# A state-space mixer whose decay rows are broadcast from memory and scanned two tiles at a time, and a top-3 expert combine moved from GpSimd to VectorE

## The diff under test

Mixer. TensorE transposes all decays once, ScalarE copies them into `decT`, and SyncE stores them to DRAM and reads them back, spread over the partitions, for two tiles at a time into three buffers. VectorE scans the `LB` rows of two tiles and both heads in one instruction, restarting at row boundaries (`ident4`, `first`), and the `EB` rows in another. The two heads' states lie on 128 partitions, and so the state update, `CE` and `ST` become one instruction of 128 x 128. The last conv tap, with the bias, is done by ScalarE out of PSUM. On TensorE the matmuls that don't need the state are issued ahead of the wait for it.

Experts. The combine of batch 0 (three gathered rows by weight, summed) goes from GpSimd to VectorE, in eight pieces beside the loop. The unrolled rounds go from 4 to 7, and a shift of 18 steps keeps the older work of `beside` at the same tiles.

```diff
@@ constants
+DECS = 3
+WIN = P + 1
@@ SyncE, mixer
+            def load_decays(m):
+                i = m % DECS
+                if m >= DECS:
+                    last = PAIR * (m - DECS) + PAIR
+                    sp.wait_ge(s_Bw, last)
+                    sp.wait_ge(s_CE, last)
+                    sp.wait_ge(s_upd, last + 1)
+                rows = dec_rows[m * PAIR * HEADS:(m + 1) * PAIR * HEADS, :]
+                sp.dma_start(LB[i].rearrange("p c h t -> p (c h t)"),
+                             rows.rearrange("(o r) t -> o (r t)", o=1).broadcast_to([P, PAIR * HEADS * WIN])).then_inc(s_dec[i], 16)
+                for h in range(HEADS):
+                    sp.dma_start(EB[i][h * NS:(h + 1) * NS, :, :],
+                                 rows.rearrange("(c h) t -> h c t", h=HEADS)[h:h + 1].broadcast_to([NS, PAIR, WIN])).then_inc(s_dec[i], 16)
+
+            sp.wait_ge(s_dce, 2)
+            sp.dma_start(dec_rows, decT[:, :]).then_inc(s_dcw, 16)
+            sp.wait_ge(s_dcw, 16)
+            for m in range(DECS):
+                load_decays(m)
@@ GpSimd, mixer
-            def make_diag(k):
-                if k >= 2:
-                    pool.wait_ge(s_dec, k - 1)
-                dk = decay[:, bass.ds(2 * k, 2)]
-                pool.tensor_tensor(diag[k % 2][:, :, :], ident[:, :].unsqueeze(1).broadcast_to([P, HEADS, P]),
-                                   dk.unsqueeze(2).broadcast_to([P, HEADS, P]), ALU.mult).then_inc(s_diag, 1)
             def decayed_c(k):
...
-                pool.tensor_tensor(CE[k % 2][:, :, :], c.unsqueeze(1).broadcast_to([NS, HEADS, P]),
-                                   EB[k % 2][:, :, :], ALU.mult).then_inc(s_CE, 1)
+                pool.tensor_tensor(CE[k % 2], C0[g % 2][:, (k % GT) * P:(k % GT + 1) * P],
+                                   EB[m % DECS][:, k % PAIR, 0:P], ALU.mult).then_inc(s_CE, 1)
@@ GpSimd, experts
-                if h == 0:
-                    pool.wait_ge(s_rg0, 16 * TOPK * BT)
-                    for i in range(BT // PAIR):
-                        r = RG[:, i * PAIR * TOPK * D:(i + 1) * PAIR * TOPK * D].rearrange("p (c d) -> p c d", d=D)
-                        w = tw[:, i * PAIR * TOPK:(i + 1) * PAIR * TOPK]
-                        pool.tensor_tensor(r, r, w.unsqueeze(2).broadcast_to([P, PAIR * TOPK, D]), ALU.mult).then_inc(s_cmb0, 1)
...
-                            pool.tensor_tensor(a, r[:, :, 0, :] if k == 1 else a, r[:, :, k, :], ALU.add).then_inc(s_cmb0, 1)
@@ VectorE, mixer
             def conv(g, j):
...
-                for k in range(TAPS):
+                for k in range(TAPS - 1):
                     i = xin[j][:, (g % BG) * GW + k:(g % BG) * GW + k + GW]
-                    w = wm("conv_w", 4 * j + k, 4 * j + k + 1)
-                    if k == 0:
-                        v.tensor_scalar(o, i, w, wm("conv_b", j, j + 1), ALU.mult, ALU.add).then_inc(s_conv, 1)
...
+            def decays(m):
+                i = m % DECS
+                v.wait_ge(s_dec[i], 48 * (m // DECS + 1))
+                lb = LB[i].rearrange("p c h t -> p (c h t)")
+                eb = EB[i].rearrange("p c t -> p (c t)")
+                v.tensor_tensor_scan(lb, lb, ident4[:, :], 0.0, ALU.mult, ALU.add).then_inc(s_L, 1)
+                v.tensor_tensor_scan(eb, eb, first[:, :], 0.0, ALU.mult, ALU.add).then_inc(s_E, 1)
+
             def front(k):
...
-                for h in range(HEADS):
-                    v.tensor_tensor_scan(LB[q][:, h, :], dec[:, h, :], ident[:, :], 0.0, ALU.mult, ALU.add).then_inc(s_L, 1)
...
-                for h in range(HEADS):
-                    v.tensor_tensor_scan(EB[q][:, h, :], dec[0:NS, h, :], zeros[0:NS, :].broadcast_to([NS, P]),
-                                         1.0, ALU.mult, ALU.add).then_inc(s_E, 1)
...
             def back(k):
...
-                for h in range(HEADS):
-                    a, z = h * P, (h + 1) * P
-                    v.scalar_tensor_tensor(ST[1 - q][:, a:z], ST[q][:, a:z], EB[q][:, h, P - 1:P],
-                                           SP[0:NS, a:z], ALU.mult, ALU.add).then_inc(s_upd, 1)
+                v.scalar_tensor_tensor(ST[1 - q], ST[q], EB[m % DECS][:, k % PAIR, P:WIN],
+                                       SP[:, 0:P], ALU.mult, ALU.add).then_inc(s_upd, 1)
...
-            v.memset(ST[0][:, 0:P], 0.0).then_inc(s_upd, 1)
-            v.memset(ST[0][:, P:DI], 0.0).then_inc(s_upd, 1)
+            v.memset(ST[0], 0.0).then_inc(s_upd, 1)
+            decays(0)
             for j in range(3):
                 conv(0, j)
             front(0)
+            decays(1)
...
                 back(k)
+                if k % PAIR == 1 and k // PAIR + 2 < TILES // PAIR:
+                    decays(k // PAIR + 2)
@@ VectorE, beside the expert loop (sums was there for batch 1, after the loop)
-        BESIDE = 4
+        BESIDE = 7
+        SHIFT = 18
...
+            SUMS = {1: 0, 2: 1, 3: 2, 5: 3, 9: 4, 12: 5, 16: 6, 20: 7}
             def beside(m):
-                if m == 0:
-                    v.wait_ge(s_cmb0, TOPK * BT // PAIR)
+                if m in SUMS:
+                    sums(SUMS[m])
+                m -= SHIFT
                 if m < 4:
-                    group_stats(A, 0, m)
-                elif m == 4:
+                    return
+                if m == 4:
                     ask_for_root(0)
@@ ScalarE, evict_in
-                    act.copy(xin[CB[j]][:, c:c + GW], src).then_inc(s_ev, 1)
+                    act.copy(xin[CB[j]][:, c:c + GW], src)
+                    if g >= 2:
+                        act.wait_ge(s_xc, 3 * (g - 2) + j + 1)
+                    w = 4 * CB[j] + TAPS - 1
+                    act.activation(cv[g % 2][CB[j]], src, ACT.Identity, scale=wm("conv_w", w, w + 1),
+                                   bias=wm("conv_b", CB[j], CB[j] + 1)).then_inc(s_ev, 1)
@@ TensorE, front and back
-                pe.wait_ge(s_diag, k + 1)
                 if k >= 2:
                     pe.wait_ge(s_Bw, k - 1)
-                pe.matmul(FR[q][:, 0:256], ones[:, :], diag[q][:, :, :].rearrange("p h t -> p (h t)"),
-                          start=True, stop=True).then_inc(s_dec, 1)
...
+                for h in range(HEADS):
+                    pe.matmul(YP[h][:, tok], XT[q][:, h * P:(h + 1) * P], MB[q][:, h, :], start=True, stop=False)
+                pe.wait_ge(s_Bw, k + 1)
+                if k >= 1:
+                    pe.wait_ge(s_upd, k + 1)
+                for h in range(HEADS):
+                    pe.matmul(SP[h * NS:(h + 1) * NS, 0:P], BW[q][:, h, :], XT[q][:, h * P:(h + 1) * P], start=True, stop=True)
                 pe.wait_ge(s_CE, k + 1)
-                pe.wait_ge(s_upd, 2 * k + 2)
+                pe.wait_ge(s_upd, k + 1)
                 for h in range(HEADS):
-                    a, z = h * P, (h + 1) * P
-                    pe.matmul(YP[h][:, tok], XT[q][:, a:z], MB[q][:, h, :], start=True, stop=False)
-                    pe.matmul(YP[h][:, tok], ST[q][:, a:z], CE[q][:, h, :], start=False, stop=True)
-                pe.wait_ge(s_Bw, k + 1)
-                for h in range(HEADS):
-                    a, z = h * P, (h + 1) * P
-                    i = pe.matmul(SP[0:NS, a:z], BW[q][:, h, :], XT[q][:, a:z], start=True, stop=True)
+                    n = slice(h * NS, (h + 1) * NS)
+                    i = pe.matmul(YP[h][:, tok], ST[q][n, :], CE[q][n, :], start=False, stop=True)
                 i.then_inc(s_S, 1)
```

More of the change, by code:

```diff
@@ L84, in build @@
         ones = sb("ones", [P, P])
+        first = sb("first", [P, PAIR * WIN])
+        ident4 = sb("ident4", [P, PAIR * HEADS * WIN])
         zeros = sb("zeros", [P, 1])
@@ L100, in build @@
         dt3 = sb("dt3", [P, NT])
-        decay = sb("decay", [P, 2 * TILES])
+        decay = sb("decay", [P, 2 * TILES + 2])
         negA = sb("negA", [P, 2])
+        decT = sb("decT", [2 * TILES, WIN])
+        dec_rows = nc.dram_tensor("dec_rows", [2 * TILES, WIN], F32, kind="Internal").ap()
         lru_c = sb("lru_c", [P, 1])
@@ L134, in carve3 @@
             return carve(a * b)[0:rows, :].rearrange("p (a b) -> p a b", a=a)
[L136 to L139, removed]
+        C0 = [carve(GW) for _ in range(2)]
+        LB = [carve(PAIR * HEADS * WIN).rearrange("p (c h t) -> p c h t", c=PAIR, h=HEADS) for _ in range(DECS)]
+        EB = [carve3(PAIR, WIN) for _ in range(DECS)]
         MB = [carve3(HEADS, P) for _ in range(2)]
         BW = [carve3(HEADS, NS) for _ in range(2)]
-        CE = [carve3(HEADS, P, NS) for _ in range(2)]
+        CE = [carve(P) for _ in range(2)]
         XT = [carve(DI) for _ in range(2)]
-        ST = [carve(DI)[0:NS, :] for _ in range(2)]
+        ST = [carve(P) for _ in range(2)]
         WU = F[:, 0:E * HID]
@@ L284, in build @@
         s_c0 = sem("s_c0")
-        s_diag = sem("s_diag")
-        s_dec = sem("s_dec")
+        s_dct = sem("s_dct")
+        s_dce = sem("s_dce")
+        s_dcw = sem("s_dcw")
+        s_dec = [sem(f"s_dec{i}") for i in range(DECS)]
```

(109 more changed lines are left out.)

34 lines of the change are left out of this document (8 added, 26 removed).

## What the kernel has to compute

```python
# layer 1, the mixer: in-projection, causal conv of 4 taps, silu, then a recurrence over 2048 tokens
xBC = silu(conv(xBC) + conv_b)                  # 384 channels: x 256 (2 heads x 128), B 64, C 64
def step(state, inp):                           # state: 2 heads x 128 x 64
    x_t, dt_t, B_t, C_t = inp
    decay = exp(dt_t * A)                       # one number for each token and head
    state = decay * state + B_t * x_t
    y_t = einsum('bhpn,bhn->bhp', state, C_t)
    return state, y_t
y = rmsnorm(ys + D * x_s) * sigmoid(z); out = y @ out_w.T
# layer 2, experts: each token goes to 3 of 12 experts
topw, sel = top_k(x @ Wg, 3); topw = softmax(topw)
y = einsum('bse,ebsd->bsd', cw, gelu(x @ Wup[e] + bup) @ Wdown[e] + bdown)
# layer 3: a gated linear recurrence; layer 4: attention and ffn on the 64 best tokens of each batch
```

## The kernel as it stood

| | before |
|---|---|
| median of 3 runs (lowest to highest) | 934.76 us (930.15 to 951.66) |
| profiled execution: time, span | 930.3 us, 928.4 us |
| TensorE busy, share of the span | 574.9 us, 62% |
| VectorE busy | 547.1 us, 59% |
| ScalarE busy | 361.5 us, 39% |
| GpSimd busy | 348.9 us, 38% |

### Profiler output for the unedited kernel

One profiled execution on the slowest core, in us unless ns is written; L12 is line 12 of the kernel. 1 busy time (PEld: TensorE's weight loads), 2 busy tenths in 40 slices (PEclk: granted clock), 3 DMA queues, 4 the chain that ended last, 5 costly groups with the idle time before them and its releaser, 6 DMA issues.

```text
span 928.4 us, 15274 instructions
## 1 busy us (share of the span) xinstructions
PE 574.9 (62%) x3366; PEld 461.6 (50%) x3367; DVE 547.1 (59%) x1582; ACT 361.5 (39%) x966; POOL 348.9 (38%) x359
## 2 busy tenths in 40 slices
PE   2777988887888705099999999768711003010063
PEld 2634655555556604099999999668601001010042
DVE  3177688889573463344444444446179279998541
ACT  5431232224344343055555555448651027322022
POOL 1033444344362167777300377820088712100000
PEclk9995599999587755589999999979865557555565
DMA  9500000000000521133322244211011201021000
GB/s 325 205 6 6 7 7 1 7 6 7 1 6 1 218 93 54 57 118 114 96 62 68 82 119 115 65 33 50 21 37 38 53 9 46 25 65 46 3 1 3
DMA packets 61904, 52.79 MB, mean 57 GB/s; under 512 B 7908, under 2 KB 50948, under 8 KB 61860
## 3 DMA queue, kind: packets, MB, share of 16 engines
q1 hardware_dynamic: 38340, 31.69, 10.6%
q0 software_dynamic: 6240, 12.73, 4.7%
q10 hardware_dynamic: 17280, 7.87, 3.0%
HBM read 24.91 MB, written 26.28 MB: 55 GB/s over the span
## 4 chain that ended last, share of the span: by engine, by line
PE 21%; POOL 19%; issue 12%; DVE 12%; ACT 2%; DMA 2%; ACTq 0%; DVEq 0%; POOLq 0%; SPq 0%
POOL F L615 11%; PE PB L1751 8%; PE PB L1764 8%; POOL slots_x L605 5%; DVE st L681 1%; DVE F L1127 1%; POOL F L624 1%; DVE A L737 1%; POOL A L630 1%; ACT A L1307 1%; PE PB L1742 1%; DVE F L1161 1%; DVE X L741 1%; DVE v L1202 1%; DVE i L1206 1%
## 5 line engine op out<-in xcount | busy, mean ns | idle before, releaser
L1472 ACT ACTIVATE HB<-PB,bup 128x128 f32<-128x128 f32 x480 | 136.7, 370 | 111.3 <-PE PB L1751 52.3
L615 POOL DMA_INDIRECT F<-slots_y,posu x96 | 103.9, 1083 | 163.6 <-DMA slots_y<-YT 135.0
L1751 PE MATMUL PB<-XGT,WUB 128*128 128x128 f32 x960 | 133.3, 283 | 16.7 <-DVE WUB L1032 16.3
L1764 PE MATMUL PB<-F,HB 128*128 x960 | 134.7, 284 | 0.1
L1751 PEld LDWEIGHTS PB<-XGT,WUB 128*128 128x128 f32 x960 | 120.2, 197 | 20.7 <-DVE WUB L1032 19.2
L1764 PEld LDWEIGHTS PB<-F,HB 128*128 128x128 f32 x960 | 118.6, 194 | 4.4 <-issue 3.1
L605 POOL DMA_INDIRECT slots_x<-A,posu x96 | 95.6, 996 | 44.8 <-issue 29.0
L1032 DVE COPY WUB<-F 128x512 f32 x120 | 55.5, 462 | 67.8 <-PE PB L1751 48.8
L1042 DVE TENSOR_TENSOR YT<-PB,bdown 128x128 f32<-128x128 f32 x120 | 35.0, 291 | 71.1 <-PE PB L1764 63.8
L1594 PE MATMUL PB<-ident,A 128*128 128x128 f32 x64 | 16.3, 412 | 96.6 <-ACT A L1307 96.6
L811 DVE SCALAR_TENSOR_TENSOR F<-F,WM 128x512 f32<-128x512 f32 x72 | 69.6, 967 | 2.6
(11 more groups left out here) (292 smaller groups left out, 1185.8 us busy)
## 6 DMA issues: line engine op xcount, KB each, us to landing
slots_x<-zt SPq DMA_DIRECT2D x2, 3840.0 KB, 20.3
XG<-slots_x SPq DMA_DIRECT2D x120, 64.0 KB
slots_y<-YT ACTq DMA_DIRECT2D x120, 64.0 KB
F<-wup SPq DMA_DIRECT2D x4, 768.0 KB, 9.4
F<-wdown SPq DMA_DIRECT2D x4, 768.0 KB, 10.9
X<-u SPq DMA_DIRECT2D x8, 256.0 KB, 5.2
x_scratch<-X SPq DMA_DIRECT2D x2, 1024.0 KB, 5.1
out<-A SPq DMA_DIRECT2D x8, 256.0 KB, 2.3
```

The source lines that it names most:

```text
L615: pool.indirect_dma_start(RG[:, (t * TOPK + k) * D:(t * TOPK + k + 1) * D], None, slots_y[0:(h + 1) * HT_ * P, :], bass.IndirectOffsetOnAx ...
L1472: m = act.activation(HB[i % 3][:, c * P:(c + 1) * P], PB[2 + i % 3][:, c * P:(c + 1) * P], ACT.Gelu, bias=bup[:, bass.ds(e * HC + c, 1)])
L1751: m = pe.matmul(PB[2 + i % 3][:, c * P:(c + 1) * P], WUB[i % 2][:, c * P:(c + 1) * P], XGT[i % 2][:, :], start=True, stop=True)
L1764: m = pe.matmul(b, HB[i % 3][:, c * P:(c + 1) * P], WD[:, bass.ds(e * HID + c * D, D)], start=(c == 0), stop=(c == HC - 1))
```

## Expected

TensorE and VectorE were taken to limit the mixer in turn. The mixer's 32 us (37 less about 5 at the start) and the expert loop's 8 to 9 gave 41 us: 935 to 894 us, 868 to 914 in 8 of 10 cases.

## Measured

New time over old: 0.9722, so faster.

| | before | after |
|---|---|---|
| median | 935.5 us (930.15 to 951.66, 4 runs) | 903.07 us (896.95 to 910.19, 4 runs) |
| ratio, 95% interval | | 0.9722 (0.9663 to 0.978) |
| profiled execution: time, span | 930.3 us, 928.4 us | 910.19 us, 908.5 us |
| first to last state update of the mixer | 73.6 to 308.3 us | 78.4 to 294.5 us |
| first to last slot transpose of the expert loop | 394.0 to 654.2 us | 379.7 to 635.2 us |

The medians are 32 us apart; 41 were forecast. The ratio is taken from fast executions alone, those within 1.5% of the fastest of the same kernel, and 0.9722 of 935.5 us is a gain of 26 us. The profiled execution after is the longest of its four, so its trace shows less of the gain than the medians do.

A forecast was written before the change was run, and what follows sets the result against it.

The forecast's parts named there:

- the conv tap: Mixer, VectorE: three first taps in four tiles go, saving about 0.8 us a tile; ScalarE gains 0.45 us a tile.
- TensorE's removed matmul: Mixer: per tile TensorE loses the decay matmul, 1.22 us at half clock and about 0.7 at full.
- TensorE's state matmuls: Mixer: matmuls making a tile's output and new state; the forecast listed no saving for them.
- The reading of TensorE's pace: Mixer: TensorE works without a gap at half clock; at full clock it is busy 48.7 of 60 us.
- The mixer's 37 us: Mixer: each tile shrinks by 0.8 to 1.6 us, about 1.15 us, and 32 tiles give 37 us.
- VectorE's 1.6 us a tile: Mixer: VectorE's work per tile falls by 1.6 us through paired scans, one state update fewer and fewer first taps.
- The scans: Mixer, VectorE: four scans, 1.43 us a tile, become one long pair for two tiles, estimated at 0.9 us a tile.
- The start: Mixer start: VectorE waits for the decays' way through DRAM before its first conv, a loss of about 5 us.
- The expert loop: Expert loop: TensorE's 11.5 us stop goes, 3 us is charged for the sums, for a gain of 8 to 9 us.
- the cost of the sums: Expert loop: sums cost VectorE about 2.5 us in each of eight steps; 3 us charged for its short lead over TensorE.

## Review

### Why the prediction came out right in sum and wrong in several of its terms

The time was forecast at 894 us (868 to 914) and is 903.07 us. The direction and the range held. The main cause of the gain is the mixer part: with the expert combine left on GpSimd, it alone gave a ratio of 0.9736 beside the whole change's 0.9722. In it, from first to last state update, VectorE's busy time fell from 170.2 to 132.3 us and TensorE's from 204.9 to 176.8 us, the latter although its clock fell. With the whole change and a matmul of 256 columns added to each tile, as many as the kernel before had, the kernel took 886.8 us, 0.9504 of the time before. Against that, the change as it was made is 16 us slower by the medians and 20 us by the ratios, because it took the decay matmul out and TensorE's clock fell (0.75 granted in the mixer, against 0.90 with the matmul). How much of the gain the pair scans, the single state update, GpSimd's relief and the state matmuls of TensorE each bring was not taken apart; the conv tap brings 5 to 7 us by the median and the ratio of the run without it, which is not clear of noise. That the sum came within 9 us of the median is partly luck: a gain that was left out and a loss that was counted as a gain stand against each other.

- **TensorE's removed matmul was counted as a gain, and it is a loss.** The forecast took 0.7 to 1.2 us a tile off TensorE's work. With a matmul of the same size put back, of a constant that nobody reads, the kernel took 886.8 us, and with dense data in it 889.2 us, against 903.1 us. The granted clock in the mixer was 0.90 and 0.87 with it and 0.75 without, and an in-projection matmul that nothing had touched took 717 and 757 ns in place of 871. A matmul of 2 columns at the same place left the clock at 0.74 and the time at 913.6 us, so it is not the place, the wait or the weight load. This is the step that failed: the tile was priced at a clock that stays what it was. On TensorE's clock, the Trainium skill, page "TensorE: Matmul & The Clock Gate", section "What's actually happening", has the rule that "the default state is throttled, and activity releases the throttle". The three runs agree with it.
- **TensorE's state matmuls were put at nothing, and they freed it of as much as the decay matmul was to.** With the two heads on different halves of the partitions, the twelve records of a tile's output and state matmuls span 1.4 us in place of 2.2 at full clock, and over the stage they cover 57.9 us in place of 81.4. That is 0.8 us a tile of TensorE's work; what it is worth in time no run shows by itself.
- **The reading of TensorE's pace.** The forecast had TensorE work without a gap at half clock. In the window it was read from, 70 to 95 us, it was busy 20.25 of 25 us, and it had stood still for 4.07 us before 74.4 us. TensorE was nearly without gaps only from 95 to 133 us (36.65 of 38).
- **The mixer's 37 us.** The tile was to shrink by 1.15 us; from first to last update the stage went from 234.7 to 216.1 us in the profiled executions, 18.6 us over 31 tiles, 0.6 us each. With the matmul in place it was 196.6 us, 38.1 us less, 1.2 us each. The forecast price of the tile was thus reached, but only at the higher clock.
- **VectorE's 1.6 us a tile** came out as 1.2 us (38 us over 31 tiles), and half of it was worth little. The scans were put at 0.9 us a tile and took 1.12. The conv tap, 0.8 of the 1.6 us, brought nothing clear of noise: with it back on VectorE, VectorE was busy 144.7 us in place of 132.3 and the kernel took 910.3 us, ratio 0.9775 against 0.9722 with overlapping intervals. That ScalarE takes the tap free of charge, as forecast, fits this; so does a tap that is hidden on either engine.
- **The start.** VectorE was to wait 5 us for the decays. It waited 8.3 us, but the first state update came only 4.8 us later (78.4 against 73.6 us), and VectorE's work between was shorter: five convs of three taps in place of four. As a price on the end, 5 us held.
- **The expert loop.** The 11.5 us stop of TensorE was to go and 3 us of new ones to come, 8 to 9 us in all. It brought 4 to 5: first to last slot transpose took 255.5 us in place of 260.2, and 256.1 us where the combine was moved and nothing else. The mis-sized term is the cost of the sums. One takes VectorE about 2.0 us (550.11 to 552.16 us in the trace), and TensorE stopped 1.15 to 1.39 us behind each of the eight. The waits on VectorE in the last part of the loop went from 16.3 to 13.8 us only: without the long stop they were 4.8 us, so 9.0 us of new ones came in place of 3. With VectorE half busy on average, its lead over TensorE was still less than one sum.

What stays open is how the chip weighs TensorE's work when it grants the clock, whether a cheaper filler than 256 columns would hold it, and how the gain divides between VectorE's relief and TensorE's.

### What to carry to other kernels

When TensorE is near the limit of a stage with waits in it, its clock is part of the sum: look at the granted clock and at the duration of one untouched matmul before and after, and price the case in which both get worse. Price each engine's matmuls or instructions whose placement changes, even where their number stays the same. Work taken from TensorE can cost time where the engine then falls to half clock; a filler matmul of 256 columns in each tile is a quick way to find out, and here it was worth 16 us of the medians. A burst moved onto an engine that is half idle is priced by that engine's lead over the one that waits for it, not by its busy share.

### What the runs showed of the hardware

- A matmul that nobody reads made the kernel faster: 886.8 and 889.2 us with 256 columns added to each of 32 tiles, 903.1 us without and 913.6 us with 2 columns. TensorE's busy time in the mixer fell from 176.8 to 160.1 us although 23.0 us of work were added.
- Two heads' matmuls that use different halves of the partitions ran at the same time: their records start at most 9 ns apart, and the four of a tile took 0.49 us at full clock, as long as the two of one head did before, where both heads used the same half and followed each other.
- VectorE's scan of 128x258 elements took 0.66 to 0.67 us in twelve of sixteen cases, all of those without GpSimd work beside it among them, and 1.68 to 1.73 us in the four in which GpSimd was at work for 1.1 us or more of it. The average of 965 ns from 80 to 290 us is a mix of the two.
- A stop of TensorE was followed by half clock. In the timeline of the kernel after, the in-projection takes 1.02 us for its two passes ahead of a stop of 6.70 us, and 1.92 and 2.08 us behind it:

```profile
211.90 1.02 PE L1645 MATMUL PB<-T,WM 128*128 128x512 f32 x2
...
220.86 0.66 PE L1659 MATMUL PB<-ident,F 128*128 128x128 f32 x2 [6.70 <-POOL F L584]
...
224.15 1.92 PE L1645 MATMUL PB<-T,WM 128*128 128x512 f32 x2
227.42 2.08 PE L1645 MATMUL PB<-T,WM 128*128 128x512 f32 x2 [1.36 <-ACT F L1383]
```

- The granted clock in the rows can be wrong. In the trace of the kernel before with the combine alone moved to VectorE, the row from 80 to 100 us has 1.00, but the matmuls there have half-clock durations. Its timeline shows 2.07 us for the two passes of an in-projection, which take 1.02 us at full clock:

```profile
80.00:100.00 20.00, 19.32 (x48) 11.26 (x49) 10.49 (x27) 2.85 (x6) 4.75 (x6) 1.00 0.00 0
```

```profile
80.57 2.07 PE L1614 MATMUL PB<-T,WM 128*128 128x512 f32 x2
```

  On this the Trainium skill, page "TensorE: Matmul & The Clock Gate", section "Seeing it yourself", warns of clock events in traces that can't be fully trusted; the row above agrees. So the readings here rest on durations beside the granted clock.
